# Evacuation of the second product and the last normalisation moved from VectorE to ScalarE and GpSimd, with the closing order of the banks changed

**Profiler page.** One profiled execution on the slowest core, in us unless ns is written; L12 is line 12 of the kernel. 1 busy time (PEld: TensorE's weight loads), 2 busy tenths in 40 slices (PEclk: granted clock), 3 DMA queues, 4 the chain that ended last, 5 costly groups with the idle time before them and its releaser, 6 DMA issues.

```text
span 1689.3 us, 30242 instructions; the slowest of 8 cores (1671.3 to 1689.3 us)
## 1 busy us (share of the span) xinstructions
PE 1480.4 (88%) x7416; PEld 667.0 (39%) x7416; DVE 1331.1 (79%) x2593; ACT 920.8 (55%) x1396; POOL 434.9 (26%) x803
## 2 busy tenths in 40 slices
PE   5799999899988676579989989999989989999986
PEld 2444444444434343224434434434434434434332
DVE  1257676577767579989989989989989989989954
ACT  5255555466654469965545545545545545546533
POOL 0112121212222123322324323323324323311101
PEclk9999999999999799979999999999999999999998
DMA  8876776546656754430101201201201201101101
GB/s 278 260 224 172 228 242 214 207 152 210 209 179 202 261 186 156 157 125 1 72 5 51 74 2 51 75 2 51 75 1 51 76 1 50 51 5 47 50 26 50
DMA packets 54717, 191.30 MB, mean 113 GB/s; under 512 B 6800, under 2 KB 6800, under 8 KB 54032
## 3 DMA queue, kind: packets, MB, share of 16 engines
q1 hardware_dynamic: 45840, 160.00, 29.5%
q0 software_dynamic: 8704, 29.37, 4.5%
HBM read 143.20 MB, written 46.14 MB: 112 GB/s over the span
## 4 chain that ended last, share of the span: by engine, by line
DVE 36%; PE 26%; issue 22%; ACT 6%; DMA 5%; DVEq 3%; POOL 1%; SPq 1%; ACTq 0%; POOLq 0%
DVE F_y L1138 7%; PE bank L773 6%; DVE F_y L1148 6%; DVE F_u L1220 4%; PE bank L618 4%; PE bank L556 4%; PE bank L737 3%; DVE F_Mn L1169 3%; PE bank L567 3%; PE bank L602 3%; DMA Wst<-w1t 2%; ACT F_g L1463 2%; DVE F_hs L1128 2%; DVE F_bst L1245 2%; ACT W2st L1435 2%
## 5 line engine op out<-in xcount | busy, mean ns | idle before, releaser
L773 PE MATMUL bank<-W2q,F_g 128*128 128x512 fp8e4 x2048 | 493.5, 383 | 50.6 <-DVE F_xt L1235 32.6
L737 PE MATMUL bank<-F_xq,W1q 128*128 128x512 bf16 x2048 | 493.6, 385 | 33.2 <-DVE F_hs L1128 33.2
L773 PEld LDWEIGHTS bank<-W2q,F_g 128*128 128x128 bf16 x2048 | 198.3, 98 | 311.3 <-issue 92.1
L737 PEld LDWEIGHTS bank<-F_xq,W1q 128*128 128x128 fp8e4 x2048 | 201.9, 100 | 289.9 <-issue 64.2
L1463 ACT ACTIVATE F_g<-F_y,cbc 128x512 bf16<-128x512 f32 x256 | 183.8, 718 | 234.7 <-DVE F_y L1148 234.7
L1451 ACT ACTIVATE F_y<-F_hs,taps 128x512 f32<-128x512 f32 x256 | 184.0, 719 | 162.7 <-DVE F_hs L1128 83.6
L1128 DVE TENSOR_TENSOR F_hs<-bank,F_m 128x512 f32<-128x512 f32 x256 | 176.7, 690 | 62.8 <-PE bank L737 48.5
L1625 POOL COPY F_carry<-F_hs 128x2 f32<-128x2 f32 x224 | 147.5, 658 | 204.6 <-DVE F_hs L1128 204.6
L1148 DVE SCALAR_TENSOR_TENSOR F_y<-F_hs,taps,F_y 128x512 f32<-128x512 f32 (+1 forms) x256 | 191.9, 749 | 0.9
L1138 DVE SCALAR_TENSOR_TENSOR F_y<-F_hs,taps,F_y 128x512 f32<-128x512 f32 (+1 forms) x256 | 190.8, 745 | 0.0
L1619 POOL COPY F_hs<-F_carry 128x2 f32<-128x2 f32 x256 | 112.6, 441 | 291.7 <-DVE F_y L1148 291.6
(11 more groups left out here) (138 smaller groups left out, 1424.7 us busy)
## 6 DMA issues: line engine op xcount, KB each, us to landing
Wst<-w1t SPq DMA_DIRECT2D x57, 512.0 KB, 8.3
xr<-x SPq DMA_DIRECT2D x32, 512.0 KB, 5.2
s_xln<-xln POOLq DMA_DIRECT2D x32, 512.0 KB, 3.7
W2st<-w2t SPq DMA_DIRECT2D x32, 512.0 KB, 3.7
F_xt<-s_xln SPq DMA_DIRECT2D x32, 512.0 KB, 3.9
out<-F_xt SPq DMA_DIRECT2D x32, 512.0 KB, 2.9
xTst<-xt SPq DMA_DIRECT2D x24, 512.0 KB, 7.1
Wst<-w2t SPq DMA_DIRECT2D x23, 512.0 KB, 7.6
```

Of the source, the lines that this page charges most:

```text
L737: mm = pe.matmul(out=B[4 + n % 3][:].rearrange("p (j t) -> p j t", t=128), lhsT=W1q[:, s // 8, e8, (s % 8) * 128:(s % 8 + 1) * 128], rhs=F ...
L773: return pe.matmul(out=B[i][:], lhsT=g[:, cs, t0:t0 + 128], rhs=W2q[:, cs, (i % 2) * 512:(i % 2 + 1) * 512], start=(cs == 0), stop=(cs == ...
```

**Old kernel.**

| what | of the profiled execution |
|---|---|
| time of the execution | 1690.85 us |
| span of the slowest core | 1689.3 us (the cores 1671.3 to 1689.3) |
| TensorE matmul busy | 1480.4 us, 88% of the span |
| VectorE busy | 1331.1 us, 79% |
| ScalarE busy | 920.8 us, 55% |
| GpSimd busy | 434.9 us, 26% |
| mean granted TensorE clock | 0.969 of full speed |
| one ScalarE pass, 128x512 (centre tap, SiLU) | 719, 718 ns |
| one ScalarE pass, 128x1024 (last normalisation) | 1237 ns |
| one ScalarE cast to bf16, 128x512 | 605 ns |
| GpSimd copies of edge columns, 128x2 | 441 and 658 ns |

**Task.**

```python
x = _layernorm(x + attn(x))          # softmax over the query axis, E = 1024, T = 2048
# feed-forward: quantised to int8 (activations) and ternary (weights)
h = bit_linear(x, w1)                # 1024 -> 4096
h = depthwise_conv1d(h)              # 3 taps along the tokens, per channel
h = silu(h)
f = bit_linear(h, w2)                # 4096 -> 1024
x = _layernorm(x + f)                # mean and variance over 1024, eps 1e-5
```

**Patch.** The four residual passes on VectorE are replaced by a scaling pass on ScalarE for each bank (into F_o) and an addition on GpSimd (into F_xt). The statistics on VectorE are replaced by a ScalarE pass that sums the row, a GpSimd product by -1/1024, a second ScalarE pass that squares the centred row and sums it, and the same GpSimd chain as before from there. The last two steps of a half are rearranged: step 14 finishes banks 0 and 1 with the last four strips, step 15 banks 2 and 3, and step 14 waits for the operands of step 15 as well. At the start of a half TensorE goes bank by bank. The residual tiles F_xt go from 6 to 4 buffers to make room for F_o.

```diff
+    F_jk = ar.put("F_jk", [128, E], BF16)
...
-    NXT = 6
+    NXT = 4
+    F_o = [ar.put(f"F_o{i}", [128, 512], F32) for i in range(4)]
...
-    NSLOT = NS + LAG + 2 * 16 + 4
+    NSLOT = NS + LAG + 2 * 16 + 8
...
-        return 30 * c + 15 + cs // 2 + 1
+        return 28 * c + 14 + cs // 2 + 1
...
                                  rhs=W2q[:, cs, (i % 2) * 512:(i % 2 + 1) * 512],
                                  start=(cs == 0), stop=(cs == HCH - 1))
 
-            if kk < 15:
+            def bank_free(i):
+                if c or half:
+                    pe.wait_ge(evac_done, 4 * (2 * c + half - 1) + i + 1)
+                else:
+                    pe.wait_ge(carry_init, 4)
+                    pe.wait_ge(m1b_done, 2)
+                    pe.wait_ge(mwb_done, 2)
+                    pe.wait_ge(exp_done, NB * NSC)
+
+            if kk == 0:
+                for i in range(4):
+                    bank_free(i)
+                    product(i, 0)
+                    mm = product(i, 1)
+                mm.then_inc(w2_mm, 1)
+            elif kk < 14:
                 for cs in (2 * kk, 2 * kk + 1):
                     for i in range(4):
-                        if cs == 0:
-                            if c or half:
-                                pe.wait_ge(res_done, 4 * (2 * c + half - 1) + i + 1)
-                            else:
-                                pe.wait_ge(carry_init, 4)
-                                pe.wait_ge(m1b_done, 2)
-                                pe.wait_ge(mwb_done, 2)
-                                pe.wait_ge(exp_done, NB * NSC)
                         mm = product(i, cs)
                 mm.then_inc(w2_mm, 1)
             else:
-                for i in range(4):
-                    product(i, HCH - 2)
-                    product(i, HCH - 1).then_inc(acc_mm, 1)
+                if kk == 14:
+                    pe.wait_ge(gq_done, HCH * c + k + 2)
+                    if c == 0 and half == 0:
+                        pe.wait_ge(w2q_done, HCH)
+                for i in (0, 1) if kk == 14 else (2, 3):
+                    for cs in range(HCH - 4, HCH):
+                        mm = product(i, cs)
+                    mm.then_inc(acc_mm, 1)
 
         pe.wait_ge(exp_done, NB * NSC)
         pe.wait_ge(xq0_done, 1)
...
                 in1=F_rec[:].unsqueeze(2).to_broadcast([128, 4, 128]),
                 op=ALU.mult).then_inc(diag_done, 1)
             if c >= 2:
-                dve.wait_ge(res_done, 8 * (c - 1))
+                dve.wait_ge(evac_done, 8 * (c - 1))
             dve.tensor_scalar(out=F_osc[c % 2][:], in0=F_clip[:],
                               scalar1=mwb[:, 1:2], scalar2=1.0 / 127.0,
                               op0=ALU.mult, op1=ALU.mult).then_inc(osc_done, 1)
...
                 .to_broadcast([128, 2, 256]),
                 op=ALU.mult).then_inc(u8_done, 1)
 
-        def residual(c, half, i):
-            j = 4 * c + 2 * half + i // 2
-            h = slice((i % 2) * 512, (i % 2 + 1) * 512)
-            xt = F_xt[j % NXT]
-            dve.wait_ge(acc_mm, 4 * (2 * c + half) + i + 1)
-            dve.wait_ge(osc_done, c + 1)
-            dve.wait_ge(xt_in[j % NXT], 16 * (j // NXT + 1))
-            t = 2 * half + i // 2
-            dve.scalar_tensor_tensor(out=xt[:, h], in0=B[i][:],
-                                     scalar=F_osc[c % 2][:, t:t + 1],
-                                     in1=xt[:, h], op0=ALU.mult, op1=ALU.add
-                                     ).then_inc(res_done, 1)
-
-        def ln2_stats(j):
-            if j:
-                dve.wait_ge(mv_done, j)
-            for h in range(2):
-                dve.wait_ge(res_done, 2 * j + h + 1)
-                dve.bn_stats(out=F_bst[:, h, :],
-                             in_=F_xt[j % NXT][:, h * 512:(h + 1) * 512]
-                             ).then_inc(bst_done, 1)
-            dve.wait_ge(bst_done, 2 * j + 2)
-            if j >= 2:
-                dve.wait_ge(nm_done, j - 1)
-            dve.bn_aggr(out=F_mv[j % 2][:],
-                        in_=F_bst[:].rearrange("p a b -> p (a b)")
-                        ).then_inc(mv_done, 1)
-
         def first_carry(q):
             dve.wait_ge(h0_mm, q + 1)
             dve.tensor_scalar(out=F_carry[:, 8 * q:8 * q + 8, 1:2],
...
         dve.wait_ge(m10_done, 1)
         first_carry(0)
         for n in range(NSLOT):
-            ev = evac_of(n)
-            if ev:
-                residual(*ev, 0)
-                residual(*ev, 1)
             if n < NS:
                 dequant(n)
             if n == 0:
...
                 unbias_xq(NJ - 2 + (n - 2) // 2)
             if n % 8 == 2 and n // 8 < 3:
                 first_carry(n // 8 + 1)
-            if ev:
-                residual(*ev, 2)
-                residual(*ev, 3)
             if 1 <= n <= NS:
                 left_tap(n - 1)
             if 2 <= n <= NS + 1:
...
                 clip_w2(n - 1 - W2_SLOT)
             if n % HCH == 16 and 0 < n // HCH < NC - 1:
                 spread_diag(n // HCH + 1)
-            for d in (1, 2):
-                ev = evac_of(n - d)
-                if ev:
-                    ln2_stats(4 * ev[0] + 2 * ev[1] + d - 1)
 
     def scalar_program(act):
         def cast_w(i):
...
             c, s = divmod(n, HCH)
             act.wait_ge(tap2_done, n + 1)
             if c >= 2:
-                if s < 30:
+                if s < 28:
                     act.wait_ge(w2_mm, w2_count(c - 2, s))
                 else:
                     act.wait_ge(acc_mm, 8 * (c - 1))
...
                 act.wait_ge(u8_done, HCH * (c - 1))
             act.copy(out=F_sbc[c % 2][:], in_=B[7][:]).then_inc(sbc_done, 1)
 
+        def scale_out(c, half, i):
+            acc = 4 * (2 * c + half) + i
+            act.wait_ge(acc_mm, acc + 1)
+            act.wait_ge(osc_done, c + 1)
+            if acc >= 4:
+                act.wait_ge(res_done, acc - 3)
+            t = 2 * half + i // 2
+            act.activation(out=F_o[i][:], in_=B[i][:], func=AF.Identity,
+                           scale=F_osc[c % 2][:, t:t + 1]).then_inc(evac_done, 1)
+
+        def row_sums(j):
+            act.wait_ge(res_done, 2 * j + 2)
+            if j:
+                act.wait_ge(sq_done, j)
+            if j >= 2:
+                act.wait_ge(ng_done, j - 1)
+            act.activation(out=F_jk[:], in_=F_xt[j % NXT][:], func=AF.Identity,
+                           accum_out=F_sm[j % 2][:]).then_inc(sum_done, 1)
+
+        def row_squares(j):
+            act.wait_ge(sum_done, j + 1)
+            act.wait_ge(ng_done, j + 1)
+            if j >= 2:
+                act.wait_ge(ve_done, j - 1)
+            act.activation(out=F_jk[:], in_=F_xt[j % NXT][:], func=AF.Square,
+                           bias=F_ng[j % 2][:, 0:1], scale=1.0,
+                           accum_out=F_sq[j % 2][:]).then_inc(sq_done, 1)
+
         def normalise(j):
             xt = F_xt[j % NXT]
             act.wait_ge(nm_done, j + 1)
...
         act.wait_ge(pv_mm, 2 * NJ)
         act.wait_ge(abs_dve, N_DVE[-1])
         act.wait_ge(w8_done, 32)
+        for p in range(2):
+            act.wait_ge(w8_stored[p], 16 * 16)
+            act.wait_ge(xqT_stored[p], 16 * 14)
         spread_copy(0, 1)
         spread_copy(1, 2)
         ln1_norm(NJ - 1)
         for n in range(NSLOT):
+            ev = evac_of(n + 1)
+            if ev:
+                scale_out(*ev, 0)
+                scale_out(*ev, 1)
+            ev = evac_of(n)
+            if ev:
+                scale_out(*ev, 2)
+                scale_out(*ev, 3)
             if n < NS:
                 centre_tap(n)
             if 1 <= n <= NS:
...
                 to_bf16(*step)
             if n >= HCH and n % HCH == 3 and n // HCH <= NC:
                 copy_scales(n // HCH - 1)
-            for d in (2, 3):
+            for d in (3, 5):
+                ev = evac_of(n - d - 1)
+                if ev:
+                    normalise(4 * ev[0] + 2 * ev[1] + d // 2 - 1)
                 ev = evac_of(n - d)
                 if ev:
-                    normalise(4 * ev[0] + 2 * ev[1] + d - 2)
+                    row_squares(4 * ev[0] + 2 * ev[1] + d // 2 - 1)
+                ev = evac_of(n - d + 1)
+                if ev:
+                    row_sums(4 * ev[0] + 2 * ev[1] + d // 2 - 1)
 
     def gpsimd_program(pool):
         pool.iota(out=iden_f[:], pattern=[[1, 128]], base=0, channel_multiplier=-1,
...
             pool.tensor_copy(out=F_carry[:, n % HCH, :],
                              in_=F_hs[n % 3][:, 512:514]).then_inc(carry_done, 1)
 
+        def add_residual(c, half, i):
+            j = 4 * c + 2 * half + i // 2
+            h = slice((i % 2) * 512, (i % 2 + 1) * 512)
+            xt = F_xt[j % NXT]
+            pool.wait_ge(evac_done, 4 * (2 * c + half) + i + 1)
+            pool.wait_ge(xt_in[j % NXT], 16 * (j // NXT + 1))
+            pool.tensor_tensor(out=xt[:, h], in0=F_o[i][:], in1=xt[:, h], op=ALU.add
```

(45 more changed lines are left out.)

**Outcome.** Run time went up by 3.7%.

The kernel after the change takes 1753.47 us, the median of 4 runs (1748.43 to 1772.51), against 1692.64 us before: a ratio of 1.0367, with a 95% interval of 1.0262 to 1.0472. It is slower by about 61 us where about 42 us less was forecast, and outside the range of 1628 to 1682 us.

What follows compares the result with a forecast made beforehand. TensorE was taken as the bound: 111 us per chunk plus 3, 2.5 and 4 gave about 120.5 us, 6 less; over seven chunks 42 us less, so likeliest 1650 us, range 1628 to 1682.

Steps and rivals of the forecast that it cites:

- TensorE would be the bound: Two-product loop, per 512-token chunk: TensorE needs 111 us; VectorE, freed of residuals and statistics, some 108 us with the scale chain.
- The sum: Per chunk with both products: 111 + 3 (spreads and transposes) + 2.5 (scale chain) + 4 (TensorE waits), about 120.5 us.
- The saving of 6 us per chunk: Seven chunks with both products: each falls from 126.9 to about 120.5 us, 42 us less over the seven.
- The end: End of the kernel, where the longer normalisation chain is exposed: its time stays within a few us.
- TensorE's waits for ScalarE: Closing steps of each half: about 1 us for the last two banks and 1 us for step 14's cast, 4 per chunk.
- 745 ns per residual pass: VectorE, each half: four residuals of 745 ns leave; with statistics and aggregates about 6 us per half, 12 us per chunk.
- the strongest way to the other side: GpSimd's adds and small operations wait behind ScalarE, delaying edge columns and both taps: about 1735 us; slower by over 2%: 0.06.

**Why the prediction was wrong.**

**The cause of the slowdown.** The change put GpSimd's small operations of the normalisation (four per tile, 128x1) where two of the four wait for a ScalarE pass that ends the same slot, and ahead of the next slot's edge copy. GpSimd takes its program in order, so the edge copy of 0.18 us stood behind waits of 3.2 and 6.9 us in the stretch looked at, and with it the centre tap, the left tap, the cast, and TensorE. Four slots of the half looked at took 4.3 to 5.1 us instead of about 3.4. With these operations two and three slots later, two of ScalarE's three passes of a tile one and two slots later to match, and all their work kept, the kernel took 1672.15 us instead of 1753.47: 81 us, more than the whole loss of 61. VectorE's wait for the centre tap fell from 58.4 us in 680 to 0.2 us in 640. That is shown. The second cause is the GpSimd addition of 1.44 us: cut to 16 of 512 columns, it gave 58 us alone (1693.9 and 1697.0 us) and 32 us on top of the later order (1640.20 against 1672.15).

The starts of VectorE's scaling pass, averaged over 12 halves of one core each, show where the loss lies. The four slots around the change of the banks took 20.8 us before the change and 18.5 after it, so there it gained; with the narrowed additions they took 15.0. The four slots of the statistics went from 12.8 to 19.0 us; with the later order they took 13.5, and with the narrowed additions alone still 18.4. The two together are 3.9 us more per half, 7.8 per chunk, near the 7.2 us by which a chunk got longer (125.2 to 132.4 us).

**What the prediction had right.** That VectorE and TensorE were close and that TensorE would be the bound once VectorE was rid of residuals and statistics: with the later order and the narrowed additions together a chunk took 118.2 us, where 120.5 was forecast, and the kernel 1640.20 us, where 1650 was forecast. The sum came near for a kernel that hides its new work (and here leaves most of the additions out); the one that was forecast did not hide it. The saving of 6 us per chunk was counted from one chunk of 126.9 us, while the seven averaged 125.2, so 42 us was some 9 us too much even by its own sum. The end came 5.6 us longer on the same core (78.6 to 84.2 us), near the few us that were allowed.

**A term of the sum that was mis-sized: TensorE's waits for ScalarE.** The prediction put about 1 us per half on TensorE's wait for the last two banks, and as much on its wait for the cast at step 14, 4 us per chunk in all. Measured were 70.7 us in 10 halves, 14 us per chunk, and that is 10 of the 12 us by which a chunk missed its forecast (132.4 against 120.5 us). The wait for the cast was the larger part, 44.9 us, 4.5 per half, and it came from the loop above: with the later order it was 6.4 us in 640. The bank wait was 25.6 us in 10 halves, 2.6 us per half; with the additions narrowed it was 8.1 us, 0.8 per half. So about 1 us was right for ScalarE's own delay, and the rest came through VectorE: a quantisation held by an addition (1.75 us instead of 0.68 in the half looked at) delays the cast, and behind the cast ScalarE scales the banks. ScalarE's total load was not the limit: it was 58% busy after the change, and with the later order the same passes left VectorE a wait of 0.2 us for the centre tap in 640 us.

**A term that was missing from the sum: what a GpSimd addition does to VectorE.** The prediction took 745 ns per residual pass off VectorE and put nothing back. Comparing the kernel with the later order as it is and with the additions narrowed, between 960 and 1600 us on one core each, the right and the left tap, the quantisation, the maximum and the minimum of VectorE were longer by 89, 20, 32, 24 and 62 ns on average (834 and 745 ns for the right tap, 484 and 422 for the minimum, for instance), 154 to 174 instructions each: 37 us over 44 additions, about 0.8 us per addition. A residual pass that VectorE does itself costs it 745 ns at most. So moving the addition away gave VectorE nothing, and the kernel that keeps the residual passes on VectorE, with the moved statistics in the later order, is the fastest of all at 1635.24 us. It is 53 us faster than the kernel before the change beside it (1688.5), so moving the statistics and closing the banks in the new order pay together; how much each gives is open.

**The step that failed: the strongest way to the other side was taken for unlikely.** The prediction described this very loop, GpSimd's small operations behind ScalarE, late edge columns and late taps, gave it 1735 us and a chance of 0.06 for slower. The sum compared only how much each engine has to do per chunk, and it has no term for GpSimd at all. It did not compare the slot of 3.47 us with the length of the new round trip. That trip is a row pass of 1.05 or 1.15 us, an accumulator read of 0.19 us, up to three small GpSimd operations (1.9 us from the start of the first to the start of the edge copy, in the half looked at), the centre tap, the SiLU and the cast (0.7, 0.7 and 0.6 us). With three operations these add up to about 5.4 us, a little over the measured rounds of 5.11 us, because ScalarE's passes overlap a little. It is longer than a slot, and it could be read from the diff with the programs of the engines laid side by side: GpSimd's wait for a ScalarE pass of slot n came before its edge copy of slot n+1, which ScalarE needs for slot n+1.

**What to carry to other kernels.**

When small work goes to an engine that also serves every slot of a loop, place it so that what it waits for was done a slot or more ago; otherwise the engine's queue turns a wait that should cost nothing into one round trip of all engines per slot. Count that round trip against the slot before counting busy time: here ScalarE was 58% and GpSimd 28% busy, and their waits for each other held the kernel. And before giving an elementwise pass with two operands in SBUF to GpSimd, price what it holds on VectorE: here about 0.8 us per addition, no less than the 745 ns in which VectorE does the pass itself.

**What the runs showed of the hardware.**

- A GpSimd addition and a VectorE instruction that both read two SBUF tiles did not run side by side. In the kernel after the change the right tap L1164 took 733 ns at least, 744 in the median and 1755 at most between 960 and 1600 us on core 1; with the additions narrowed the most was 752. VectorE's scaling from a bank (one tile in a bank, one in SBUF) stayed between 673 and 693 ns in the kernel after the change, and the three of them that started while an addition ran, in that kernel and in the one with the later order, took 0.68 to 0.69 us. The Trainium skill says this in "SBUF — State Buffer", section "Who interferes with whom": a VectorE instruction with two SBUF inputs contends with a GpSimd instruction that reads SBUF, and the pair of ports that the two share is an exclusive lock. The trace agrees: a minimum of VectorE that began 0.25 us after an addition took 1.49 us instead of 0.42 and ended 0.28 us after it.
- GpSimd is held too: the same 128x2 edge copy took 0.18 us where VectorE stood waiting and 0.65 us (at 1141.18 us in the kernel after) where it followed an addition and a quantisation ran. Of the 256 edge copies on core 1, the 80 that met no VectorE instruction but the scaling from a bank took 0.17 to 0.20 us, and the 176 others 0.39 us in the median and 1.01 us at most.
- One stall of TensorE cost more than its own length. On core 1 after the change, TensorE stood 2.87 us for the scaled bank until 1143.22 us, and the granted clock of the stretch behind it was 0.63 on average, so partly the lower level, 1.2 GHz:

```profile
core 1: us, PE busy (x) PEld busy (x) DVE busy (x) ACT busy (x) POOL busy (x), PEclk, DMA share, GB/s
1138.00:1143.20 5.20, 2.35 (x11) 0.89 (x10) 5.20 (x7) 2.57 (x5) 4.34 (x6) 1.00 0.01 3
1143.20:1147.80 4.60, 4.58 (x13) 1.65 (x14) 2.79 (x4) 2.29 (x4) 1.95 (x2) 0.63 0.00 0
1147.80:1153.00 5.20, 5.20 (x26) 2.35 (x24) 4.88 (x8) 1.70 (x3) 1.93 (x2) 1.00 0.00 0
```

The chain of waits shows the eight matmuls of the first product there in 3.29 us instead of 1.74, so about 1.5 us came on top of the stall of 2.87 us.
